# Product with V: the turned probabilities as weights, V streaming, and two output banks

**Trace summary.** The page is one execution under the profiler, slowest core; times in us unless marked ns, Lnnn a source line. Parts: engine busy times, 40 slices in busy tenths (PEclk is TensorE's granted clock), DMA queues, the critical chain, the costliest instruction groups (busy, mean ns, idle before and its releaser), DMA issues.

```text
span 955.3 us, 15891 instructions
## 1 busy us (share of the span) xinstructions
PE 921.6 (96%) x4969; PEld 506.9 (53%) x4969; DVE 872.2 (91%) x1652; ACT 685.1 (72%) x922; POOL 663.3 (69%) x631
## 2 busy tenths in 40 slices
PE   4798999999999999999999999999999999999995
PEld 2354555555555555555555555555555555555553
DVE  6999899899899999989989989989989989998985
ACT  3786776777776777777777777777677777676682
POOL 0999867767866866866866866876776786686600
PEclk9999999999999999999999999999999999999998
DMA  8799999999999999999999999999999999999843
GB/s 255 213 252 255 271 266 263 271 271 253 261 261 271 247 284 257 247 265 261 231 273 275 234 262 264 249 250 270 258 264 266 258 256 260 267 258 275 174 89 67
DMA packets 360133, 237.06 MB, mean 248 GB/s; under 512 B 304624, under 2 KB 323184, under 8 KB 360048
## 3 DMA queue, kind: packets, MB, share of 16 engines
q1 hardware_dynamic: 360048, 236.03, 100.0%
HBM read 157.35 MB, written 3.15 MB: 168 GB/s over the span
## 4 chain that ended last, share of the span: by engine, by line
PE 92%; DVE 4%; DMA 2%; issue 1%; ACT 1%; POOL 0%; SPq 0%; ACTq 0%; POOLq 0%; DVEq 0%
PE O L430 13%; PE O L432 13%; PE O L431 13%; PE T L389 13%; PE S L412 12%; PE S L413 12%; PE S L414 12%; PE T L396 2%; DVE scores L667 1%; DVE v_low L632 1%; DMA scores<-in_L_gnn_input_dram 1%; DMA pT<-rows 1%; DVE rows L702 0%; PE T L360 0%; PE O L437 0%
## 5 line engine op out<-in xcount | busy, mean ns | idle before, releaser
L305 POOL TENSOR_SCALAR mask<-adj_sb 128x1024 bf16<-128x1024 int32 x288 | 314.5, 1092 | 214.2 <-DVE rows L702 178.7
L519 ACT ACTIVATE scores<-scores,nbias,e_row 128x2048 f32<-128x2048 f32 x144 | 301.7, 2095 | 146.5 <-DVE nbias L677 145.1
L307 POOL TENSOR_SCALAR mask<-mask 128x1024 bf16<-128x1024 bf16 x288 | 329.1, 1143 | 23.7
L692 DVE SCALAR_TENSOR_TENSOR pT<-T,pT 128x512 f16<-128x512 f32 x288 | 197.9, 687 | 59.5 <-ACT pT L532 55.2
L430 PE MATMUL O<-pT,v_high 128*128 128x512 f16 x576 | 218.3, 379 | 3.8 <-DVE pT L692 2.2
L412 PE MATMUL S<-kT,qT_high 128*128 128x512 f16 x576 | 218.4, 379 | 0.6 <-ACT kT L482 0.6
L413 PE MATMUL S<-kT,qT_high 128*128 128x512 f16 x576 | 218.3, 379 | 0.0
L414 PE MATMUL S<-kT,qT_low 128*128 128x512 f16 x576 | 218.3, 379 | 0.0
L432 PE MATMUL O<-pT,v_low 128*128 128x512 f16 x576 | 218.3, 379 | 0.0
L431 PE MATMUL O<-pT,v_high 128*128 128x512 f16 x576 | 218.3, 379 | 0.0
L532 ACT ACTIVATE pT<-T 128x512 f16<-128x512 f32 x288 | 168.8, 586 | 54.7 <-PE T L389 53.7
(11 more groups left out here) (86 smaller groups left out, 576.6 us busy)
## 6 DMA issues: line engine op xcount, KB each, us to landing
adj_sb<-in_adj_dram SPq DMA_DIRECT2D x288, 512.0 KB, 4.9
x_res<-in_x_dram SPq DMA_DIRECT2D x12, 256.0 KB, 3.3
out_dram<-o_sb SPq DMA_DIRECT2D x11, 256.0 KB, 3.1
scores<-in_L_gnn_input_dram SPq DMA_DIRECT2D x3, 768.0 KB, 7.4
pT<-rows SPq DMA_TRANSPOSE x144, 6.7
scores<-in_L_gnn_input_dram SPq DMA_DIRECT2D x1, 512.0 KB, 8.1
scores<-in_L_gnn_input_dram SPq DMA_DIRECT2D x1, 256.0 KB, 6.4
out_dram<-o_sb SPq DMA_DIRECT2D x2, 128.0 KB, 1.8
```

Source lines behind the costliest of these rows:

```text
L305: nc.gpsimd.tensor_scalar(half_mask, adj_sb[:, m % ADJ_RING], 1.0, 0.0, ALU.min, ALU.max).then_inc(clamped, 1)
L307: nc.gpsimd.tensor_scalar(half_mask, half_mask, BIG, -BIG, ALU.mult, ALU.add).then_inc(mask_ready, 1)
L519: nc.scalar.activation(p, p, ACT.Exp, bias=nbias[:, U % 2, i:i + 1], scale=e_row[:, U // THIRDS % 2, i:i + 1], accum_out=sums[:, U % 3, i: ...
L692: nc.vector.scalar_tensor_tensor(out=low, in0=bank("p", part)[:, 0:(TILES - D) * at_once * P].rearrange("p (t c) -> p t c", t=TILES - D), ...
```

**Starting point.**

| | before |
|---|---|
| time, median of 3 runs (range) | 955.64 us (955.56 to 956.94) |
| the profiled execution: its own time, span in the profile | 957.04 us, 955.3 us |
| busy: PE, PEld, DVE, ACT, POOL | 921.6, 506.9, 872.2, 685.1, 663.3 us |
| PE busy from 120 to 900 us | 780 of 780 us |
| chain that ended last, by engine | PE 92%, DVE 4%, DMA 2%, issue 1%, ACT 1% |
| granted TensorE clock from 120 to 900 us | 1.00 |
| copy of the output to oT (L549) | 36, 0.59 us each |
| last product's matmul starts; its merge starts | 944.14 us; 945.95 us |

**Reference program.**

```python
anchor_adj = jnp.einsum('md,de,ne->mn', xx_anchor, weight, input)
scores = jnp.where(adj > 0, anchor_adj, NEG_PAD)
atten = jax.nn.softmax(scores / TEMPERATURE, axis=1)
...   # atten times input, added to x, then a layer norm of each row
```

**Modification.** The product takes the turned probabilities as weights, one 128 x 128 piece for each row tile and half, and streams V's block, 128 columns: twelve matmuls of 128 columns a block. The first matmul of a unit streams 512 columns, three blocks of zeros and V's first block, and opens the whole bank. The output comes out unturned, so copy_o, turn_back, oT and the "o" turns go. There are two output banks, used in turn by units, and two banks of T; the second output bank serves as a third turning bank for the first 12 turns.

```diff
-        v = [sb(f"v_{h}", [P, NB, D], f16) for h in ("high", "low")]
+
+
+        ZEROS = TILES - 1
+        v_high_all = sb("v_high", [P, THIRDS, ZEROS + STEPS, D], f16)
+        v_low_all = sb("v_low", [P, NB, D], f16)
+        OPEN_ORDER = (TILES - 1, *range(TILES - 1))
...
-        T = [ctx.enter_context(nc.psum_tensor(f"T{b}", [P, CH], f32)) for b in range(3)]
-        O = ctx.enter_context(nc.psum_tensor("O", [P, CH], f32))
+        T = [ctx.enter_context(nc.psum_tensor(f"T{b}", [P, CH], f32)) for b in range(2)]
+        O = [ctx.enter_context(nc.psum_tensor(f"O{b}", [P, TILES, D], f32)) for b in range(2)]
...
-            turns += [("o", o_at(t))] * (o_at(t) is not None)
...
+        BORROWED = 12
+        banks = T + [O[1].rearrange("p t d -> p (t d)")]
+        home, before, holder = {}, {}, {}
+        for n, turn in enumerate(turns):
+            home[turn] = n % (3 if n < BORROWED else 2)
+            before[turn] = holder.get(home[turn])
+            holder[home[turn]] = turn
+        assert turns[BORROWED - 1][0] == "k" and holder[2] == turns[BORROWED - 1]
+
+        def v_high_of(n):
+            return v_high_all[:, n // STEPS, ZEROS + n % STEPS]
+
+        def v_high_blocks(j):
+            h, first = divmod(j * BLOCKS, STEPS)
+            return v_high_all[:, h, ZEROS + first:ZEROS + first + BLOCKS]
+
+        def v_opening(h):
+            return v_high_all[:, h, 0:TILES]
+
         def bank(kind, index):
-            return T[turn_of[kind, index] % 3]
+            return banks[home[kind, index]]
...
+            nc.gpsimd.memset(v_high_all[:, :, 0:ZEROS], 0.0).then_inc(zeros_ready, 1)
...
+            def bank_is_free(turn):
+
+                kind, index = turn
+                if kind == "p":
+                    pe.wait_ge(low_ready, index + 1)
+                elif kind == "x":
+                    pe.wait_ge(xlow_set, index + 1)
+                elif kind == "q":
+                    pe.wait_ge(qlow_set, index + 1)
+                else:
+                    k_is_set(pe, index)
+
             def take_bank(kind, index):
-                n = turn_of[kind, index]
-                if n < 3:
-                    return T[n]
-                was, at = turns[n - 3]
-                if was == "p":
-                    pe.wait_ge(low_ready, at + 1)
-                elif was == "o":
-                    pe.wait_ge(merged, at + 1)
-                elif was == "x":
-                    pe.wait_ge(xlow_set, at + 1)
-                elif was == "q":
-                    pe.wait_ge(qlow_set, at + 1)
-                else:
-                    k_is_set(pe, at)
-                return T[n % 3]
+                if before[kind, index] is not None:
+                    bank_is_free(before[kind, index])
+                return bank(kind, index)
...
-            def turn_back(U):
-                b = take_bank("o", U)
-                pe.wait_ge(oT_ready, U + 1)
-                for i in range(TILES):
-                    last = nc.tensor.transpose(b[:, i * P:(i + 1) * P], oT[:, i * P:(i + 1) * P], ident[:])
                 last.then_inc(turned, 1)
...
-                    wait(pe, oT_ready, U)
+                    wait(pe, merged, U - 1)
+                    if U == 0:
+                        pe.wait_ge(zeros_ready, 1)
+                    if U == 1:
+                        bank_is_free(turns[BORROWED - 1])
                     if U < THIRDS:
                         pe.wait_ge(v_low, CHUNKS * (U + 1))
                 n = U % THIRDS * STEPS + j
                 high, low = (pT[:, C % P_RING, :, h, b] for h in range(2))
-                nc.tensor.matmul(O[:], v[0][:, n], high, start=(j == 0), stop=False)
-                nc.tensor.matmul(O[:], v[0][:, n], low, start=False, stop=False)
-                nc.tensor.matmul(O[:], v[1][:, n], high, start=False, stop=(j == STEPS - 1)).then_inc(pv_done, 1)
+                for i in OPEN_ORDER:
+                    to = O[U % 2][:, i]
+                    if j == 0 and i == OPEN_ORDER[0]:
+                        nc.tensor.matmul(O[U % 2][:], high[:, i], v_opening(U % THIRDS), start=True, stop=False)
+                    else:
+                        nc.tensor.matmul(to, high[:, i], v_high_of(n), start=False, stop=False)
+                    nc.tensor.matmul(to, high[:, i], v_low_all[:, n], start=False, stop=False)
+                    last = nc.tensor.matmul(to, low[:, i], v_high_of(n), start=False,
+                                            stop=(j == STEPS - 1 and i == OPEN_ORDER[-1]))
+                last.then_inc(pv_done, 1)
...
-            def copy_o(U):
-                act.wait_ge(pv_done, STEPS * (U + 1))
-                if U:
-                    act.wait_ge(turned, turn_of["o", U - 1] + 1)
-                nc.scalar.copy(oT[:], O[:]).then_inc(oT_ready, 1)
...
-                dve.wait_ge(turned, turn_of["o", U] + 1)
-                b = bank("o", U)[:].rearrange("p (t d) -> p t d", t=TILES)
+                dve.wait_ge(pv_done, STEPS * (U + 1))
+                b = O[U % 2]
```

More of the change, by code:

```diff
@@ L96, in build @@
         pT = sb("pT", [P, P_RING, TILES, 2, BLOCKS, P], f16)
-        oT = sb("oT", [P, TILES * P], f32)
         acc = sb("acc", [P, TILES, D], f32)
@@ L123, in build @@
         part_mags = sb("part_mags", [P, K_PIECES], f32)
-        mags = sb("mags", [P, P], f32)
-        pow2 = sb("pow2", [P, P], f32)
         wide = sb("wide", [P, 2, 4], f32)
@@ L133, in build @@
         shift = sb("shift", [P, TILES], f32)
+        mags, pow2 = o_sb[:, 0], o_sb[:, 1]
         S = [ctx.enter_context(nc.psum_tensor(f"S{b}", [P, 2 * CH], f32)) for b in range(2)]
-        T = [ctx.enter_context(nc.psum_tensor(f"T{b}", [P, CH], f32)) for b in range(3)]
-        O = ctx.enter_context(nc.psum_tensor("O", [P, CH], f32))
+        T = [ctx.enter_context(nc.psum_tensor(f"T{b}", [P, CH], f32)) for b in range(2)]
+        O = [ctx.enter_context(nc.psum_tensor(f"O{b}", [P, TILES, D], f32)) for b in range(2)]
         v_raw = scores[:, 1, 1:4].rearrange("p t (b d) -> p (t b) d", d=D)
-        def o_at(t):
-            return (t - 6) // STEPS - 1 if t % STEPS == 6 and 1 <= t // STEPS <= UNITS else None
         def group_at(t, step, first):
@@ L199, in build @@
         x_rec_ready, x_even_ready = sem("x_rec_ready"), sem("x_even_ready")
+        zeros_ready = sem("zeros_ready")
         zeroed, ident_ready, ident16_ready = sem("zeroed"), sem("ident_ready"), sem("ident16_ready")
@@ L211, in build @@
         dma_turned = [sem(f"dma_turned{j}") for j in range(P_RING)]
-        pv_done, oT_ready, merged = sem("pv_done"), sem("oT_ready"), sem("merged")
+        pv_done, merged = sem("pv_done"), sem("merged")
         fall_ready, shrunk, total_ready = sem("fall_ready"), sem("shrunk"), sem("total_ready")
@@ L375, in turn_k @@
                 for h in range(2):
-                    for i in range(CH // P):
-                        last = nc.tensor.transpose(b[:, h * CH + i * P:h * CH + (i + 1) * P], v[h][:, j * CH // P + i], ident16[:])
+                    for i in range(BLOCKS):
+                        of = v_low_all[:, j * BLOCKS + i] if h else v_high_of(j * BLOCKS + i)
+                        last = nc.tensor.transpose(b[:, h * CH + i * P:h * CH + (i + 1) * P], of, ident16[:])
                 last.then_inc(turned, 1)
@@ L389, in turn_p @@
                         last = nc.tensor.transpose(b[:, at:at + P], scores[:, U % 2, D + i, of:of + P], ident[:])
-                last.then_inc(turned, 1)
-            def turn_back(U):
-                b = take_bank("o", U)
-                pe.wait_ge(oT_ready, U + 1)
-                for i in range(TILES):
-                    last = nc.tensor.transpose(b[:, i * P:(i + 1) * P], oT[:, i * P:(i + 1) * P], ident[:])
                 last.then_inc(turned, 1)
@@ L429, in product @@
                 high, low = (pT[:, C % P_RING, :, h, b] for h in range(2))
-                nc.tensor.matmul(O[:], v[0][:, n], high, start=(j == 0), stop=False)
-                nc.tensor.matmul(O[:], v[0][:, n], low, start=False, stop=False)
-                nc.tensor.matmul(O[:], v[1][:, n], high, start=False, stop=(j == STEPS - 1)).then_inc(pv_done, 1)
+                for i in OPEN_ORDER:
[8 more added lines that the diff above has]
+                last.then_inc(pv_done, 1)
             def keep_busy(count):
                 for _ in range(count):
-                    nc.tensor.matmul(O[:], ident16[:], qT[0][:, 0], start=True, stop=True)
+                    nc.tensor.matmul(O[0].rearrange("p t d -> p (t d)"), ident16[:], qT[0][:, 0], start=True, stop=True)
             pe.wait_ge(ident_ready, 1)
@@ L460, in _ @@
                     turn_p(starts[t])
-                if o_at(t) is not None:
-                    turn_back(o_at(t))
                 if x_at(t) is not None:
@@ L477, in v_high_part @@
                 blocks = slice(j * (CH // P), (j + 1) * (CH // P))
```

(10 more changed lines are left out.)

**Outcome.** The edit hardly moved the run time (+0.39%).

The changed kernel takes 959.99 us (median of 4 runs, 958.76 to 960.37), the kernel before 955.78 us (4 runs, 955.56 to 956.94): a ratio of 1.0039, 95% interval 1.0022 to 1.0057, so about 4 us slower. The profiled executions differ by 2.8 us, 958.1 against 955.3 us of span.

What follows compares the result with a forecast made beforehand. TensorE was taken to bound the kernel, its own time and waits before it counting. Sum: 955.6 - 15.8 - 1.4 + 7 + 6 + 14 = 965, stated as 964 us since some waits would be shorter; range 945 to 982 us.

Steps and rivals of the forecast that it cites:

- slower as the likeliest side: Whole kernel: chance of slower 0.67, faster 0.26, within 0.2% 0.07.
- 14 us of waits: TensorE's probability turns behind x turns and q products: with two turning banks, 22 waits of 0.62 us, +14 us.
- The forecast had 7 us: Product on TensorE: twelve 128-column matmuls take 0.660 us a block against 0.648, +0.012 x 576 = +7 us.
- won't help much, since exponentials mostly wait for nbias: ScalarE: losing the output copy hardly helps the late split behind an exponential, so bank waits remain.
- the way named as the strongest to the other side: ScalarE, free of 36 copies, splits early enough that bank waits vanish: 951 us; chance of faster overall 0.26.
- Turning back: TensorE, output of each unit: four f32 turns, 0.44 us, go away; over 36 units -15.8 us.
- the wide opening: TensorE, each unit's first matmul still streams 512 columns: +0.16 x 36 = +6 us.
- 1.4 had been counted: Kernel's end, last product to its merge: copy to oT and turning go, about -1.4 us beyond the turn.

**Why the prediction was right in direction and wrong in size.**

The forecast was 964 us, in a range of 945 to 982, with slower as the likeliest side; 959.99 was measured, 4.2 us slower instead of 8. Two terms were off, in opposite directions, and the direction came out right by luck: without the 14 us of waits that it counted on, the forecast's own sum is 951 us, faster than before. Those waits did not come. The kernel was slower all the same because the short matmuls and what follows them cost twice what the forecast had.

The main cause of the slowdown is the short matmuls themselves. Twelve of 128 columns take 0.67 us a block where three of 512 took 0.648. With only the operands of the product swapped in the old kernel, everything else in place, the time rose by 14.8 us, and TensorE, which bounds the kernel, did not stand still anywhere between 120 and 935 us. The forecast had 7 us, from eight matmuls that took 0.44 us, 0.055 each; the timeline gives hundredths of a microsecond, which over eight leaves about 1 ns open in each. Over 24 they take 0.0558, and the 0.8 ns missing in each are 5.5 us over 576 blocks; a matmul of 512 columns takes 0.2158. If the rest goes by columns, the 0.0558 and the 0.2158 give a fixed part of (4 x 0.0558 - 0.2158) / 3 = 0.0025 us a matmul; nine more matmuls a block pay it nine more times, 0.0225 us a block or 13 us over 576 blocks. About 1.5 us more lie in the f32 turns of probabilities: each, of four matmuls, takes about 5 ns longer where the product is of short matmuls (10.61 against 10.48 us for the 24 turns of a group of rows); why is not shown. Changing the order of the twelve, so that no two in a row add into the same columns, changed nothing (960.18 us), so it is not the adding in place. Each matmul, short or long, has a weight load of its own here, so no run tells whether the fixed part belongs to the matmul or to the load. The Trainium skill, "TensorE: Matmul & The Clock Gate", section "Wait — 56ns, not 53.3ns?", gives a warm matmul N columns at 2.4 GHz plus about 2.5 ns. The starts here, at a granted clock of 1.00, agree.

The step that failed is the +14 us of waits for a turning bank. The forecast took the old trace, where a part of the probabilities was read out of its bank 0.62 us after the next part's turn began, and held that with two banks this would become a wait 22 times; dropping ScalarE's copy of the output "won't help much, since exponentials mostly wait for nbias". The changed kernel has no such wait: at the place the forecast looked at, the bank is free 0.39 us early. Most exponentials do wait for nbias, in both kernels; but the one just ahead of the turn of x had its bias at 432.33 in the kernel before and began at 433.30, behind the copy. The copy was not just its 0.59 us: ScalarE stood in front of it until the unit's last product was done, 32.0 us in 35 waits. With the copy and its wait put back into the changed kernel, the time rose to 968.26 us, and between 120 and 935 us TensorE stopped at every one of the 20 turns of probabilities behind a turn of x or a product q, 8.2 us in all. So the way named as the strongest to the other side did happen, the waits vanished; but with the short matmuls at 14 us instead of 7 that ends near 959, not 951.

Two terms held. Turning back cost 0.436 us 36 times (15.7 us), and the wide opening 0.16 us 36 times (5.8 us): for a group of rows, three of the first less three of the second are the 0.83 us by which a group gets shorter from the kernel with only its operands swapped to the changed one. From the last product to its merge the end gained 1.55 us, 1.1 of it beyond the turn itself, where 1.4 had been counted. Balance: +14.4 (12 groups of rows, each 1.20 us longer with only the operands swapped) + 5.8 - 15.7 = +4.5 us, against the 12 x 0.37 = 4.4 us that the groups of the changed kernel are longer than before. Less the 1.1 us at the end that is 3.4, between the 2.8 us of the profiled executions and the 4.2 us of the medians.

The terms do not all come back when undone. With each unit's opening matmul cut from 512 to 128 columns the changed kernel took 957.57 us, 2.4 less and not 5.7; with V as weights and streams of 512 columns again, the output left turned, 948.45, 11.5 less and not 18.8. Both traces show most of the rest as new breaks, stretches in which TensorE stands still, 4.1 and 8.2 us more than the changed kernel has. Some of them are waits for a turning bank, some are not, such as 2.9 us of waits for probabilities that DMA turns in the kernel with the narrow opening. Whether they would go with a third turning bank was not tried.

**What to carry to other kernels.**

Splitting a wide matmul costs its fixed part once for each new one: read it from the distance between starts over twenty or more, since 0.8 ns, thousands of times, is microseconds. An operation that goes takes with it the wait in front of it; where the engine's next operation began only after it, as the exponential did here, count that wait and all that stood behind it. And when an engine that bounds the kernel gets faster, look at the slack of the next wait (0.39 us here) before counting the gain.

**What the runs showed of the hardware that was not expected.**

An elementwise operation of VectorE on 128 x 128 f32 (the merge into acc) took a steady 341 ns with one of its tensors in PSUM (336 to 348), and between 336 and 1,203 ns with both in SBUF. In the kernel without turning back, four such merges took 3.17 us, beside GpSimd's mask operations in the same stretch:

```profile
375.30 3.17 DVE L713 SCALAR_TENSOR_TENSOR acc<-acc,shrink,oT 128x128 f32<-128x128 f32 x4
```

```profile
375.91 1.04 POOL L304 TENSOR_SCALAR mask<-adj_sb 128x1024 bf16<-128x1024 int32 x1
377.03 1.04 POOL L306 TENSOR_SCALAR mask<-mask 128x1024 bf16<-128x1024 bf16 x1
```

The Trainium skill, "SBUF — State Buffer", section "SBUF: two separate sides", says that a VectorE operation with two SBUF inputs and a GpSimd operation that reads SBUF take a shared pair of ports in turn, each for its whole length. The trace agrees. With both tensors in SBUF, the 29 merges that overlap no GpSimd operation took 336 to 351 ns, and the 67 that overlap one took 447 to 1,203; the longest, of about 1.2 us, end some 0.14 us after the GpSimd operation beside which they began. With one tensor in PSUM, in the kernel before, 88 merges overlap a GpSimd operation and took 336 to 347 ns all the same. No run took GpSimd's work away.
